# Softmax reciprocals turned back from 16 columns read 32 times, in a feed-forward, attention, feed-forward block

## What was changed

The reciprocals are no longer copied to `block_sum`. The instruction that turns back reads `den_r` itself, 16 columns, each repeated 32 times by a stride of zero. `den` has three steps in place of four, so in the groups before the last the turn back stands one position earlier, and the filler matmuls after the last sums are 10 in place of 13.

```diff
-BUSY_DEN = 13
+BUSY_DEN = 10
...
-        DEN_STEPS = 4
+        DEN_STEPS = 3
...
                 elif n == 1:
                     ins = dve.reciprocal(den_r[:, :], block_sum[:, :, SUM_ROW])
                 elif n == 2:
-                    ins = dve.tensor_copy(blocks, den_r[:, :].unsqueeze(2).to_broadcast([P, BLOCKS, SLOT]))
-                elif n == 3:
 
                     wait(dve, head_scaled, s)
-                    ins = dve.transpose(den_back[:, :], blocks.rearrange("p b c -> p (b c)"))
+                    ins = dve.transpose(den_back[:, :].rearrange("p (b c) -> p b c", c=SLOT),
+                                        den_r[:, :].unsqueeze(2).to_broadcast([P, BLOCKS, SLOT]))
                 ins.then_inc(den_step, 1)
```

## The computation

```python
x = x + 0.5 * ffn(layernorm(x))     # x: (4, 1024, 128); 8 experts, the best 2 weighted
x = x + attn(layernorm(x))          # 16 heads of 8
x = x + 0.5 * ffn(layernorm(x))

def attn(x, Wq, bq, Wk, bk, Wv, bv, Wo, bo):
    q, k, v = heads(x @ Wq + bq), heads(x @ Wk + bk), heads(x @ Wv + bv)
    q, k = apply_rope(q), apply_rope(k)
    scores = einsum('bhqd,bhkd->bhqk', q, k) / sqrt(8)
    attn = softmax(scores, axis=-1)
    out = einsum('bhqk,bhkd->bhqd', attn, v)
    return join_heads(out) @ Wo + bo
```

## Where the time went without the edit

| | us |
|---|---|
| median of 3 runs | 304.02 |
| the profiled execution | 304.03 |
| its span on the slowest core | 302.2 |
| TensorE busy | 284.1 (94%) |
| VectorE busy | 229.0 (76%) |
| ScalarE busy | 193.1 (64%) |
| GpSimd busy | 38.4 (13%) |

### One profiled run, no edit

One profiled execution on the slowest core, in us unless ns is written; L12 is line 12 of the kernel. 1 busy time (PEld: TensorE's weight loads), 2 busy tenths in 40 slices (PEclk: granted clock), 3 DMA queues, 4 the chain that ended last, 5 costly groups with the idle time before them and its releaser, 6 DMA issues. The chain is left out here.

```text
span 302.2 us, 3927 instructions; the slowest of 8 cores (301.3 to 302.2 us)
## 1 busy us (share of the span) xinstructions
PE 284.1 (94%) x1321; PEld 190.3 (63%) x1321; DVE 229.0 (76%) x421; ACT 193.1 (64%) x289; POOL 38.4 (13%) x38
## 2 busy tenths in 40 slices
PE   7788999999999998799999999999989999989993
PEld 3456888888888875475545545455333667768871
DVE  3599999687879998899899898898520453648684
ACT  1598786886886622730766676676789337949760
POOL 4010090000100003690000010001010018000000
PEclk9999999999999999999999999999999999999997
DMA  5856918133220211021110011000000000053301
GB/s 135 232 136 110 312 51 141 23 73 62 36 52 20 60 27 28 1 46 28 28 33 0 18 24 47 2 0 10 2 0 9 2 1 0 2 156 77 47 1 35
DMA packets 14373, 15.61 MB, mean 52 GB/s; under 512 B 2130, under 2 KB 8954, under 8 KB 14226
## 3 DMA queue, kind: packets, MB, share of 16 engines
q1 hardware_dynamic: 14354, 15.37, 21.6%
HBM read 12.70 MB, written 0.31 MB: 43 GB/s over the span
## 5 line engine op out<-in xcount | busy, mean ns | idle before, releaser
L755 ACT ACTIVATE ffn_h<-ffn_h_ps,kept_b_col 128x512 f32<-128x512 f32 x96 | 61.4, 695 | 28.8 <-PE ffn_h_ps L102 23.9
L617 DVE TENSOR_TENSOR ffn_h_lo<-ffn_h,ffn_h_hi 128x1024 fp32r<-128x1024 f32 x48 | 58.4, 1222 | 19.1 <-ACT ffn_h_hi L761 19.0
L1355 ACT ACTIVATE kept_region<-attn_all_ps 128x512 f32<-128x512 f32 x96 | 50.6, 607 | 30.7 <-PE attn_all_ps L1466 30.4
L1214 DVE TENSOR_REDUCE kept_neg_max_part<-attn_all_ps 128x1 f32<-128x512 f32 x96 | 60.1, 682 | 7.2 <-PE attn_all_ps L1430 7.0
L102 PE MATMUL ffn_h_ps<-kept_turned,kept_w_hi 128*128 128x512 f32 x192 | 64.4, 400 | 0.9 <-ACT ffn_h L755 0.8
L761 ACT ACTIVATE ffn_h_hi<-ffn_h 128x1024 fp32r<-128x1024 f32 x48 | 51.1, 1068 | 0.9 <-PE ffn_y_ps L102 0.9
L102 PEld LDWEIGHTS ffn_h_ps<-kept_turned,kept_w_hi 128*128 128x128 f32 x192 | 36.0, 189 | 11.4 <-ACT ffn_h L755 2.4
L102 PE MATMUL ffn_y_ps<-ffn_h_hi,kept_w_hi 128*128 128x512 f32 x96 | 38.7, 403 | 2.0 <-DVE ffn_h_lo L617 1.9
L102 PE MATMUL ffn_h_ps<-kept_turned,kept_w_lo 128*128 128x512 f32 x96 | 37.2, 397 | 0.9 <-DVE kept_w_lo L633 0.9
L102 PE MATMUL ffn_y_ps<-ffn_h_lo,kept_w_hi 128*128 128x512 f32 x96 | 37.7, 393 | 0.0
L102 PE MATMUL ffn_y_ps<-ffn_h_hi,kept_w_lo 128*128 128x512 f32 x96 | 37.5, 391 | 0.0
(11 more groups left out here) (166 smaller groups left out, 328.4 us busy)
## 6 DMA issues: line engine op xcount, KB each, us to landing
ffn_c_wide<-combine_weights SPq DMA_DIRECT2D x24, 256.0 KB, 4.7
kept_region<-in_W SPq DMA_DIRECT2D x16, 256.0 KB, 6.2
kept_rope<-in_rope SPq DMA_DIRECT2D x1, 1024.0 KB, 9.0
kept_x_all<-in_x SPq DMA_DIRECT2D x2, 256.0 KB, 5.0
kept_turned<-kept_high_k SPq DMA_DIRECT2D x24, 16.0 KB
kept_region<-in_W SPq DMA_DIRECT2D x1, 320.0 KB, 4.5
kept_first_query<-kept_high_q SPq DMA_DIRECT2D x4, 64.0 KB, 2.1
attn_query<-kept_high_q SPq DMA_DIRECT2D x4, 64.0 KB, 2.2
```

What stands on the lines that cost most here:

```text
L617: dve.tensor_tensor(h_lo[:, i % 2, c], h[:, i % H_RING, c], h_hi[:, i % 2, c].bitcast(F32), ALU.subtract).then_inc(lo_ready, 1)
L755: act.activation(h[:, i % H_RING, c, :], h_ps[:, c, :], ACT.Gelu_apprx_tanh, bias=kept.b_col[:, e * HC + c:e * HC + c + 1]).then_inc(gelu_ ...
L1214: dve.tensor_reduce(neg_max_part[:, h, q, j:j + 1], a_bank(n), AX.X, ALU.max, negate=True).then_inc(a_drained, 1)
L1355: act.activation(prob[:, k % 2, pair * PAIR + n, :], s_bank(g * EXPS + PAIR * p + n), ACT.Exp, scale=SCALE).then_inc(exp_done, 1)
```

## A guess before measuring

The prediction took VectorE's chain in the last head group to bound the kernel there; removing its copy gave 304.02 - 0.46 = 303.56 us, with nothing counted for the other copies. It forecast 303.6 us, range 302.9 to 304.2 us.

## On the chip

The edit hardly moved the run time (-0.18%).

The changed kernel takes 303.38 us, the median of 20 runs, beside 304.02 us for the kernel before in as many runs. The ratio is 0.9982, with a 95% interval of 0.9974 to 0.9989, which is 0.3 to 0.8 us less. In a later comparison it took 303.34 us beside 304.10 us, ratio 0.9975 (0.9965 to 0.9984). Some executions, with the change or without it, fall in a slower state, with a lower granted clock on some cores; the ratios are taken from the other runs alone and are not the quotients of the medians.

What follows compares the result with a forecast made beforehand.

Steps and rivals of the forecast that it cites:

- its sum: Whole kernel: 304.02 - 0.46 = 303.56 us, with only the last head group's copy counted.
- VectorE's chain alone bounds the last group: End of attention: nothing else is left to do, so the copy's 0.46 us lies wholly on the path.
- three fillers fewer take off 0.75 us: TensorE, last group: 3 x 0.25 = 0.75 us, more than 0.46 us, so output matmuls don't wait for fillers.
- the turn back, the second transpose, keeps its length: VectorE, last group: still 0.71 us from 16 repeated columns, as it reads and writes 512 elements per partition.
- the strongest way to the other side: Turn back at twice its 0.71 us: last group loses 0.71, gains 0.46 us, time 304.3 us; slower beyond 0.3%: chance 0.07.
- the three earlier copies are worth nothing: Earlier head groups: copies of about 0.42 us each lie under score matmuls; counted nothing, at best part of 0.8 us.
- what follows moves up whole: After the attention: everything waits on its last result, so the 0.46 us gain passes on whole.
- the gain stays under 0.3%: Whole kernel: gain of 0.15%; chance 0.78 of within 0.3%, 0.15 of faster by more.
- the lower part of the range: From 302.9 us: holds a little of the 0.8 us VectorE wait, or a last stage with slightly better clock.

## Review

### Why the prediction was right, and its sum 0.2 us too small

The main cause. The kernel became 0.64 us faster by the medians (304.02 to 303.38 us, ratio 0.9982, 0.9974 to 0.9989) because the stretch from the start of the last head group's first transpose, which turns its softmax sums, to the second feed-forward phase fell from 4.55 to 3.90 us on every core: 0.46 us is the copy and its gap on VectorE, 0.19 us the filler matmuls that held the output matmuls up. Both parts of the change were needed. With the copy gone and 13 fillers kept, the stretch stayed at 4.55 us and the time at 304.52 us beside 304.57. With the copy kept and 10 fillers, the stretch was 4.36 us.

- That VectorE's chain alone bounds the last group, so that its copy lies wholly on the path, worth 0.46 us. Right in size: the multiplies start 1.79 us after the first transpose in place of 2.25. But it lies on the path only once fillers are taken out; in the kernel before, VectorE's first multiply was done while TensorE was still in its fillers, and the last filler released the first output matmul.
- That three fillers fewer take off 0.75 us, more than the copy, so that the output matmuls don't come to wait for fillers. This is the step that failed. It reckoned how much each side moves and took for granted that both started level. They didn't: 13 fillers ended later than VectorE's first multiply, and the first output matmul stood at 2.88 us after the first transpose's start both with the copy and without it. The trace before had a sign of it: the first multiply starts at 240.89 us and takes 0.28 us, and the output matmul starts only at 241.52 us, 0.35 us after the multiply's end. With the copy kept and ten fillers it follows the multiply's start by 0.35 us in place of 0.63. So taking three out gave a further 0.19 us. Each filler is also worth 0.23 us rather than 0.25: 13 of them last 3.25 us, 10 last 2.56 us. The term of the sum should have been 0.65 us, and the time 304.02 - 0.65 = 303.37 us, where 303.38 was measured.
- That the turn back, the second transpose, keeps its length when it reads 16 columns 32 times each. Right: median 706 ns after, 709 ns before, so the strongest way to the other side, a turn back of twice the length, did not come about. The Trainium skill, "Vector Engine (DVE) Microarchitecture Reference", section 3.8, says that the transpose is pipelined to one element per cycle and lane; equal times for equal numbers of elements agree with that, though no run here changes the number.
- That the three earlier copies are worth nothing. Right: the attention takes 121.0 to 121.2 us up to the last group's first transpose with them and without them, and a kernel that kept these three and dropped only the last had the same 3.90 us behind it. This rests on the stretches; that kernel's time, with a ratio of 1.0011 (0.9983 to 1.0038), doesn't show the gain. TensorE's weight loads there wait for ScalarE, 7.0 us in nine waits before and after, and the one wait of 0.8 us for VectorE is still there.
- That what follows moves up whole. Right, and shown with a larger dose: six more copies in the last group, with 22 fillers, made the stretch 2.58 us longer and the kernel 2.64 us slower (306.74 us beside 304.10, with an interval of 2.4 to 3.3 us).
- That the gain stays under 0.3% and the time between 302.9 and 304.2 us, most likely 303.6. Right: 0.2%, 303.38 us. But what the lower part of the range was meant for, a little of a 0.8 us wait for VectorE or a better clock in the last phase, isn't what took the time below 303.56: the wait is unchanged, the granted clock of the slowest core from 262 to 300 us is 0.99 before and after, and the further 0.19 us came from the fillers.

### What to carry to other kernels

Filler matmuls that bridge a wait are a second deadline beside the work they cover: here the first output matmul started only when both the last filler was through and its data were there. When the covered chain gets shorter, cut the fillers with it; here the shorter chain alone gained nothing. To see which of the two binds, look at the waits of the first real weight load and of its matmul. No wait for the other engine at either, as with 13 fillers, meant that the fillers were the bound. A wait at the matmul itself, 0.23 us with the copy and ten fillers, meant that they ended in time. A wait at the load alone, as in the changed kernel (0.20 us), lay between: its ten fillers still held the matmul up by 0.06 us, which cost nothing in the end. A gain as small as the scatter between runs can still be read from a stretch that is the same on all cores, if a larger dose shows that the stretch reaches the end.

### What the runs showed of the hardware

- A repeated read (stride of zero, 16 columns 32 times) costs VectorE's transpose of 128x512 fp32 nothing: 706 ns beside 709 ns from 512 columns, medians of four.
- TensorE idled a little more with 7 fillers (its first output matmul waited 0.46 us) and its granted clock stayed at 1.00, the 2.4 GHz level, on the slowest core from 238.5 to 244 us and from 262 to 300 us.
- In the kernel with 13 fillers and no copy, the weight load of the first output matmul starts at 241.09 us and its matmul at 241.32 us, 0.23 us apart; with 7 fillers both start at 240.93 us. So the load runs ahead while the last filler is still at work. The Trainium skill, "TensorE: Matmul & The Clock Gate", section "Architectural detail: the array is 16× 32×32, not 1× 128×128", says that TensorE's queue can pull weight loads ahead of matmuls in flight; the trace agrees. It means that the load's start isn't the moment at which fillers stop holding things up.
- Fillers of 128x512 follow each other every 0.23 us ((5.28 - 1.88) / 15, from 22 and 7 of them) at a granted clock of 1.00.
